# First body of a Mamba-and-FFN layer kernel: spline weights by paired matmuls, and a new order of the work behind them

### What does this kernel compute?

```python
def spline_reconstruct(control_points, out_size, in_size):
    n = out_size * in_size
    idx, f = _catmull_rom_grid(control_points.shape[0], n)      # t = linspace(0, n_ctrl - 1, n); i = floor(t); f = t - i
    p0, p1, p2, p3 = (control_points[idx[0]], control_points[idx[1]], control_points[idx[2]], control_points[idx[3]])
    f2 = f * f
    f3 = f2 * f
    w = 0.5 * (2.0 * p1 + (p2 - p0) * f + (2.0 * p0 - 5.0 * p1 + 4.0 * p2 - p3) * f2 + (3.0 * p1 - p0 - 3.0 * p2 + p3) * f3)
    return w.reshape(out_size, in_size)

def _L0_ffn_ref(hidden_states, gate_cp, up_cp, down_cp):
    gate_w = spline_reconstruct(gate_cp, INTER, HIDDEN)         # INTER 1024, HIDDEN 256
    up_w = spline_reconstruct(up_cp, INTER, HIDDEN)
    down_w = spline_reconstruct(down_cp, HIDDEN, INTER)
    gate = jnp.einsum('bsh,ih->bsi', hidden_states, gate_w)
    up = jnp.einsum('bsh,ih->bsi', hidden_states, up_w)
    return jnp.einsum('bsi,hi->bsh', silu(gate) * up, down_w)

def _L0_attn_ref(hidden_states, in_proj_w, conv_w, conv_b, A_log, dt_bias, D, norm_w, out_proj_w):
    proj = hidden_states @ in_proj_w.T
    gate, hBC, dt = jnp.split(proj, [INTER, INTER + CONV_DIM], axis=-1)   # 512, 768, 32 heads
    # causal depthwise conv of 4 taps over hBC, silu, split into xs, B, C
    # dt = softplus(dt + dt_bias); chunked state-space scan with decay exp(A dt)
    # y = (Y_diag + Y_off + D xs) * silu(gate); RMS norm; y @ out_proj_w.T
...
xn = _layernorm(x, axis=-1)                                     # x: (2, 2048, 256)
x = x + _L0_attn_ref(xn, ...) + _L0_ffn_ref(xn, ...)
```

### Which lines change?

- The spline matmuls of gate and up alternate and take the two halves of TensorE's rows (partitions 0 to 63 and 64 to 127); down comes behind them. Before, all main units used the lower half and the corrections the upper one.
- The basis is written by ScalarE in 16 activations of 129 columns over all partitions, not by GpSimd in two multiplications.
- VectorE normalizes the input ahead of the chain that shifts the coefficients, and takes over the high part of the input projection's weights from ScalarE.
- SyncE stores gate and up, then loads both, then stores and loads down.
- The slots of the first body have a new order: SP (the spline) is an item of its own; DT, X0, X1 and X2 stand ahead of gate's transposes, X3 ahead of up's. DT, LOG, SCAN and DECAY sit in later slots, since the order has changed.
- The pattern in `segr` is written by ScalarE in a slot of its own (PAT), with the output weights behind it; GpSimd sets `segl` once gate's transposes are done.

```diff
...
 FILL_ALONE = dict(enumerate([
-    ("T", 0), ("DT", 0), ("X", 0), ("W", "gate"), ("W", "up"), ("X", 1), ("GU", 0), ("C", 0), ("GU", 1),
-    ("W", "down"), ("X", 2), ("DN", 0), ("GU", 2), ("C", 1), ("X", 3), ("DN", 1), ("C", 2), ("GU", 3), ("X", 4),
-    ("GU", 4), ("DN", 2), ("C", 3), ("X", 5), ("DN", 3), ("C", 4), ("GU", 5), ("C", 5), ("DN", 4), ("GU", 6),
-    ("Z", 0), ("Z", 1), ("DN", 5), ("Z", 2), ("GU", 7), ("DN", 6), ("Z", 3), ("DN", 7)]))
+    ("T", 0), ("SP", 0), ("DT", 0), ("X", 0), ("X", 1), ("X", 2), ("W", "gate"), ("X", 3), ("W", "up"), ("GU", 0), ("X", 4),
+    ("C", 0), ("GU", 1), ("X", 5), ("C", 1), ("W", "down"), ("DN", 0), ("GU", 2), ("PAT", 0), ("DN", 1), ("GU", 3), ("C", 2),
+    ("Z", 0), ("DN", 2), ("GU", 4), ("C", 3), ("DN", 3), ("Z", 1), ("C", 4), ("GU", 5), ("C", 5), ("DN", 4), ("Z", 2),
+    ("GU", 6), ("DN", 5), ("Z", 3), ("GU", 7), ("DN", 6), ("DN", 7)]))
 FILL = {True: FILL_SSD, False: FILL_ALONE}
...
-DT_SLOT = {True: 1, False: 1}
-LOG_SLOT = {True: 9, False: 4}
-SCAN_SLOT = {True: 13, False: 12}
-DECAY_SLOT = {True: 15, False: 14}
+DT_SLOT = {True: 1, False: 2}
+LOG_SLOT = {True: 9, False: 12}
+SCAN_SLOT = {True: 13, False: 17}
+DECAY_SLOT = {True: 15, False: 19}
 SPLIT_SLOT = 18
...
-def spline_unit(n):
-    if n == SPLINE_UNITS - 1:
-        return slice(P // 2, P), 0, RPP * 16
-    return slice(0, P // 2), 512 * n, min(512 * n + 512, WROW)
+SPLINE_ORDER = ([(i, n) for n in range(SPLINE_UNITS) for i in (0, 1)] + [(2, n) for n in range(SPLINE_UNITS)])
+FIX = SPLINE_UNITS - 1
+def spline_half(i, n):
+    return 3 * (n == FIX) + i
+def spline_cols(n):
+    return 512 * n, min(512 * n + 512, WROW)
+def spline_evac(m):
+    i, n = SPLINE_ORDER[m]
+    return sum((k == FIX) == (n == FIX) for _, k in SPLINE_ORDER[:m + 1])
+def spline_last(i):
+    return spline_evac(SPLINE_ORDER.index((i, FIX - 1)))
...
-        raw_w = {"gate": gz[:, :, :].rearrange("p a b -> p (a b)"),
+        raw_w = {"gate": basis[:, 0:NSAMP // P],
                  "up": raw_in[:, :, :].rearrange("p a b -> p (a b)")[:, 0:NSAMP // P],
...
-            for i, kind in enumerate(KINDS):
+            def store_w(i, kind):
                 sp.wait_ge(sm[f"spline_{kind}"], 1)
                 sp.dma_start(w_dram[i].rearrange("(p j r) -> p j r", p=P, r=SEG), wv[i][:]).then_inc(sm[f"st_{kind}"], 16)
+            def load_w(i, kind):
                 sp.wait_ge(sm[f"st_{kind}"], 16)
-                if kind == "up":
+                if kind == "gate":
+                    sp.wait_ge(sm["spline_psum"], len(SPLINE_ORDER))
+                elif kind == "up":
                     sp.wait_ge(sm["in_low"], 1)
+                    sp.wait_ge(sm["in_dt"], 1)
                 wide = FFN if kind == "down" else HID
                 rows = w_dram[i][0:NSAMP].rearrange("(b p h) -> p b h", p=P, h=wide)
                 sp.dma_start(raw_w[kind].rearrange("p (n h) -> p n h", h=wide), rows).then_inc(sm[f"ld_{kind}"], 16)
+            store_w(0, "gate")
+            store_w(1, "up")
+            load_w(0, "gate")
+            load_w(1, "up")
+            store_w(2, "down")
+            load_w(2, "down")
...
                     sp.wait_ge(sm["y_off"], NQ * s)
+                else:
+                    sp.wait_ge(sm["w_trans"], len(W_GROUPS))
                 for n in range(8):
...
                 else:
-                    sp.wait_ge(sm["pattern"], 5)
+                    sp.wait_ge(sm["pattern"], 1)
+                    sp.wait_ge(sm["minus_set"], 4)
                 for n in range(4):
...
                     last = nc.tensor.transpose(psum[W_BANKS[0]][:, i * P:(i + 1) * P],
-                                               pcoef[:, i, :, :, :].rearrange("p a b c -> p (a b c)"), ident[:])
+                                               pcoef[:, 2 * i:2 * i + 2, :, :].rearrange("p a b c -> p (a b c)"), ident[:])
                 last.then_inc(sm["poly_t"], 1)
                 pe.wait_ge(sm["poly_t_ready"], 1)
-                pe.wait_ge(sm["basis_ready"], 2)
-                for i in range(3):
-                    for n in range(SPLINE_UNITS):
-                        m = SPLINE_UNITS * i + n
-                        if m >= len(W_BANKS):
-                            i0, n0 = divmod(m - len(W_BANKS), SPLINE_UNITS)
-                            if n0 == SPLINE_UNITS - 1:
-                                pe.wait_ge(sm["spline_dve"], i0 + 1)
-                            else:
-                                pe.wait_ge(sm["spline_act"], (SPLINE_UNITS - 1) * i0 + n0 + 1)
-                        rows, c0, c1 = spline_unit(n)
-                        nc.tensor.matmul(psum[W_BANKS[m % len(W_BANKS)]][:, 0:c1 - c0], pcoef_t[rows, i, :],
-                                         basis[rows, c0:c1], start=True, stop=True).then_inc(sm["spline_psum"], 1)
+                for m, (i, n) in enumerate(SPLINE_ORDER):
+                    if m >= len(W_BANKS):
+                        i0, n0 = SPLINE_ORDER[m - len(W_BANKS)]
+                        pe.wait_ge(sm["spline_dve" if n0 == FIX else "spline_act"], spline_evac(m - len(W_BANKS)))
+                    half = spline_half(i, n)
+                    rows = slice(P // 2 * (half % 2), P // 2 * (half % 2) + P // 2)
+                    bank = psum[W_BANKS[m % len(W_BANKS)]]
+                    if n == FIX:
+                        pe.wait_ge(sm["basis_ready"], RPP)
+                        moving = basis[rows, :].rearrange("p (j r) -> p j r", r=SEG)[:, :, 0:16]
+                        result = bank[:, 0:RPP * 16].rearrange("p (j r) -> p j r", r=16)
+                    else:
+                        c0, c1 = spline_cols(n)
+                        pe.wait_ge(sm["basis_ready"], (c1 - 1) // SEG + 1)
+                        moving, result = basis[rows, c0:c1], bank[:, 0:c1 - c0]
+                    nc.tensor.matmul(result, pcoef_t[rows, half // 2, :], moving, start=True,
+                                     stop=True).then_inc(sm["spline_psum"], 1)
...
                 if kind == "gate":
-                    pe.wait_ge(sm["spline_act"], 3 * (SPLINE_UNITS - 1))
+                    pe.wait_ge(sm["spline_act"], 3 * FIX)
                     pe.wait_ge(sm["spline_dve"], 3)
...
+            def basis_columns():
+                act.wait_ge(sm["power_ready"], 1)
+                for j in range(RPP):
+                    nc.scalar.activation(basis[:, j * SEG:(j + 1) * SEG], power[:], ACT.Identity,
+                                         scale=seg_of[:, j:j + 1]).then_inc(sm["basis_ready"], 1)
             def spline():
...
                                      ACT.Copy).then_inc(sm["poly_t_ready"], 1)
+                for m, (i, n) in enumerate(SPLINE_ORDER):
+                    if n == FIX:
+                        continue
+                    flat = wv[i][:, :, :].rearrange("p a b -> p (a b)")
+                    c0, c1 = spline_cols(n)
+                    act.wait_ge(sm["spline_psum"], m + 1)
+                    nc.scalar.activation(flat[:, c0:c1], psum[W_BANKS[m % len(W_BANKS)]][:, 0:c1 - c0],
+                                         ACT.Copy).then_inc(sm["spline_act"], 1)
                 act.wait_ge(sm["ld_in"], 16)
-                nc.scalar.activation(win_h[:], raw_in[:], ACT.Copy).then_inc(sm["in_high"], 1)
                 nc.scalar.activation(wdt[:], raw_in[:, :, NIN - R3:NIN - R3 + HEADS], ACT.Copy).then_inc(sm["in_dt"], 1)
-                for i in range(3):
-                    flat = wv[i][:, :, :].rearrange("p a b -> p (a b)")
-                    for n in range(SPLINE_UNITS - 1):
-                        m = SPLINE_UNITS * i + n
-                        rows, c0, c1 = spline_unit(n)
-                        act.wait_ge(sm["spline_psum"], m + 1)
-                        nc.scalar.activation(flat[:, c0:c1], psum[W_BANKS[m % len(W_BANKS)]][:, 0:c1 - c0],
-                                             ACT.Copy).then_inc(sm["spline_act"], 1)
-            def out_weights():
                 act.wait_ge(sm["ld_const"], 16 * N_CONST)
                 nc.scalar.activation(a_neg[:], alog[:], ACT.Exp).then_inc(sm["set_act"], 1)
+            def out_weights():
                 act.wait_ge(sm["ld_out"], 16)
...
                     if not B:
-                        spline()
-                        out_weights()
+                        basis_columns()
+                elif kind == "SP":
+                    spline()
+                elif kind == "PAT":
+                    act.wait_ge(sm["own_ready"], 1)
+                    nc.scalar.activation(segr[:].rearrange("p q f (j l) -> p (q f) j l", j=4),
+                                         bass.AP(own, 0, [[5 * REP - 3, P], [0, 2 * NQ], [1, 4], [0, P]]),
+                                         ACT.Copy).then_inc(sm["pattern"], 1)
+                    out_weights()
                 elif kind == "NT":
...
+            for t in range(NQ):
+                normalize(0, t)
```

(69 more changed lines are left out.)

### What does the profiler show before the change?

One profiled execution on the slowest core, in us unless ns is written; L12 is line 12 of the kernel. 1 busy time (PEld: TensorE's weight loads), 2 busy tenths in 40 slices (PEclk: granted clock), 3 DMA queues, 4 the chain that ended last, 5 costly groups with the idle time before them and its releaser, 6 DMA issues.

```text
span 866.4 us, 14498 instructions
## 1 busy us (share of the span) xinstructions
PE 784.4 (91%) x5307; PEld 546.3 (63%) x5369; DVE 628.0 (72%) x975; ACT 533.1 (62%) x1029; POOL 297.6 (34%) x329
## 2 busy tenths in 40 slices
PE   0969989999999999999999999999999999999775
PEld 0458865668566775668566775667566775667334
DVE  7536647877778768777778768777878768767665
ACT  0456358753977468754877468754877458754782
POOL 4352124512443134512443034512453035412442
PEclk9989999999999999999999999999999999999998
DMA  4162300030201220030201220030201310040100
GB/s 155 49 214 75 46 25 2 8 56 4 75 4 31 33 73 1 9 55 5 74 3 29 36 73 2 9 55 4 74 3 26 41 50 1 9 55 5 50 1 24
DMA packets 33526, 33.42 MB, mean 39 GB/s; under 512 B 11312, under 2 KB 28464, under 8 KB 33072
## 3 DMA queue, kind: packets, MB, share of 16 engines
q1 hardware_dynamic: 33456, 32.50, 16.3%
HBM read 23.81 MB, written 8.68 MB: 37 GB/s over the span
## 4 chain that ended last, share of the span: by engine, by line
PE 65%; DVE 14%; ACT 9%; issue 6%; DMA 3%; POOL 2%; another core or an unknown queue 1%; SPq 0%; DVEq 0%; ACTq 0%; POOLq 0%
PE ps L558 26%; PE ps L580 17%; PE ps L618 7%; PE ps L599 4%; DVE lm L385 3%; ACT lm L923 3%; PE ps L762 3%; PE ps L754 2%; ACT lm L925 2%; DVE acc L1096 2%; DMA spline_w<-wv 1%; PE ps L626 1%; DVE y L1084 1%; DVE res L1201 1%
## 5 line engine op out<-in xcount | busy, mean ns | idle before, releaser
L385 DVE TENSOR_TENSOR lm<-lm,gm 128x512 f32<-128x512 f32 x200 | 157.8, 792 | 88.4 <-ACT lm L925 88.2
L923 ACT ACTIVATE lm<-ps 128x512 f32<-128x512 f32 x256 | 151.4, 592 | 101.4 <-PE ps L599 63.0
L925 ACT ACTIVATE lm<-lm 128x512 f32<-128x512 f32 x256 | 161.6, 631 | 8.0
L618 PE MATMUL ps<-lm,xpad 128*32 128x128 f32 x2048 | 107.9, 285 | 26.0 <-DVE y L1084 15.1
L1096 DVE SCALAR_TENSOR_TENSOR acc<-pre,cw,acc 128x512 f32<-128x512 f32 x144 | 119.7, 831 | 15.1 <-ACT halo L876 15.0
L580 PE MATMUL ps<-wdn,inter 128*128 128x256 f32 x512 | 121.7, 380 | 0.7
L558 PE MATMUL ps<-xnt_h,wgu_h 128*128 128x512 f32 x256 | 111.2, 434 | 10.6 <-DVE gz L1140 10.6
L385 POOL TENSOR_TENSOR lm<-lm,gm 128x512 f32<-128x512 f32 x56 | 75.5, 1348 | 129.1 <-ACT lm L925 128.8
L618 PEld LDWEIGHTS ps<-lm,xpad 128*32 128x32 f32 x2048 | 41.3, 108 | 106.7 <-issue 78.3
L832 ACT ACTIVATE th<-ps 128x512 f32<-128x512 f32 x96 | 56.9, 592 | 83.2 <-PE ps L558 79.9
L580 PEld LDWEIGHTS ps<-wdn,inter 128*128 128x128 f32 x512 | 96.3, 190 | 13.7 <-issue 1.4
(11 more groups left out here) (177 smaller groups left out, 1283.5 us busy)
## 6 DMA issues: line engine op xcount, KB each, us to landing
e_sb<-e_rows SPq DMA_DIRECT2D x64, 128.0 KB, 5.0
xin<-in_hidden_states SPq DMA_DIRECT2D x16, 256.0 KB, 3.9
res<-in_hidden_states SPq DMA_DIRECT2D x16, 256.0 KB, 3.0
out<-res SPq DMA_DIRECT2D x16, 256.0 KB, 2.5
spline_w<-wv SPq DMA_DIRECT2D x3, 1032.0 KB, 8.9
segl<-a_parts SPq DMA_DIRECT2D x96, 8.0 KB
segr<-a_parts SPq DMA_DIRECT2D x96, 8.0 KB
raw_in<-in_in_proj_w SPq DMA_DIRECT2D x1, 1376.0 KB, 6.9
```

The source lines that it names most:

```text
L385: return eng.tensor_tensor(slot, slot, gm[:, k // G, :].unsqueeze(1).broadcast_to([P, 4, P]), ALU.mult)
L618: last = nc.tensor.matmul(py[32 * j:32 * j + 32, (g // 2) * P:(g // 2 + 1) * P], xpad[:, q % 2, head(g, j), :], lm[:, k % 4, j * P:(j + 1) ...
L923: nc.scalar.activation(slot, pseg[k % 2][:], ACT.Relu).then_inc(sm["seg_read"], 1)
L925: nc.scalar.activation(slot, slot, ACT.Exp, scale=-1.0).then_inc(sm["l_ready"], 1)
```

### How long did it take before?

| quantity | value |
|---|---|
| time, median of 3 runs | 873.55 us (870.5 to 873.84) |
| profiled execution, its own time | 868.14 us |
| span of the profiled execution | 866.4 us |
| TensorE busy | 784.4 us (91%) |
| VectorE busy | 628.0 us (72%) |
| ScalarE busy | 533.1 us (62%) |
| GpSimd busy | 297.6 us (34%) |
| granted TensorE clock, mean | 0.989 |

### Faster or slower?

The kernel now needs 1.1% less time.

The changed kernel takes 859.33 us (median of 6, 858.37 to 863.61), the kernel before 870.45 us beside it (6 runs, 868.6 to 873.84): 11.1 us less by the medians. The ratio is 0.9888, 95% interval 0.9862 to 0.9914, so about 1.1% faster.

The account below looks back on a forecast made before the run. Only the first body changes: a serial path binds it to about 62 us, then TensorE, busy to 113. Savings of 16 to 17 us, less 1 to 3 for ScalarE and 0 or 1 for decay rows: 14 us faster, 859.5 us, range 852 to 868.

Parts of the forecast that it names:

- The spline starts 3 to 4 us earlier: First body, before the spline: VectorE's 3.70 us multiplication beside GpSimd's basis writing should take about half a microsecond.
- The spline takes 15 to 16 us and ends near 36 us: First body's spline matmuls, 21.9 us before: paired halves need about half their time, saving 6 us; end 36, not 46.
- The 6.74 us of waiting for up's load are filled: Behind the spline: gate and up return near 44 to 46 us, by when TensorE has done DT and three conv blocks.
- What the front gains comes off the end: First body, 62 to 113 us: TensorE is busy without a gap, so serial-path savings shorten it if nothing else takes over.
- ScalarE's pattern costs 1 to 3 us: Dense part: pattern and output weights add some 5 us to ScalarE, may hold projection banks, giving 1 to 3 us back.
- The decay rows are just hidden: Second body's decay rows start later in the order, through one queue: taken as just hidden, or 1 us.

### Why the prediction came out right, and where its sum was wrong

**Main cause.** The 11 us come from TensorE's spline matmuls in pairs on the two halves of its rows. With the units put back into their old order, matrix by matrix, and everything else as changed, the second body started at 116.67 us, as before the change (116.78; with the pairs 105.56), and the kernel took 873.9 us beside 868.71 us for the kernel before (ratio 1.003, 1.0003 to 1.0057). So the other changes by themselves brought nothing at the second body, though the spline started 6.0 us earlier with them too: the first FFN matmul came 5.5 us earlier, with 2.8 us more of the projections done, and waits and slow restarts behind it took that back.

The pairs work in two ways. A pair takes 1.71 us, as long as one unit alone. And during the pairs the clock rose to its higher level, so that the last matrix's single units took 0.86 us; unpaired, a large unit took 1.71 us throughout 20 us of unbroken work. The spline takes 12.1 us with pairs and 19.8 us without, 7.7 us apart. In these two traces some 4 to 4.5 us of that are overlap (at the same pace of 1.71 us, the fifth and sixth large result were taken from 23.56 us on with pairs, the sixth at 28.09 us without) and some 2.5 us the clock (from the first to the last large result of the last matrix 2.58 us, not 5.12). Another 2.1 us were lost between the spline and the first FFN matmul, where the projections began at the lower clock too (the DT projection took 1.93 us, not 1.08), and 1.2 us behind it.

What the clock would be worth without any pair is open. With TensorE kept busy ahead of an unpaired spline, the traced execution fell back to the lower clock at once (granted 0.50) and gained nothing, but ten executions scattered from 856.05 to 874.11 us. By an estimate from its mean clock (0.989), the fastest hardly had the lower level throughout its spline, and it is below every execution of the changed kernel (858.37 us and more). So a clock that is up may be worth as much as the pairs; the pairs brought it up in every trace in which they stood.

The Trainium skill, "TensorEngine Tiling (Array Packing)", Key Properties, says that different tiles of the array can execute in parallel. Here the trace agrees: two 64-row units in 1.71 us.

**The spline starts 3 to 4 us earlier: right in mechanism, too small.** It started 6.0 us earlier. The VectorE multiplication that took 3.70 us beside GpSimd's writing of the basis took 0.45 us. With the basis given back to GpSimd it took 3.59 us again, the spline started 2.4 us later, the second body 3.3 us later, and the kernel took 861.5 us. The Trainium skill, "SBUF — State Buffer", "SBUF: two separate sides", gives a reason: a GpSimd operation that reads SBUF and a VectorE operation with two inputs in SBUF contend for one pair of ports, and the loser waits for the whole instruction. The trace agrees, 3.59 us against 0.26 us. What I had left out: VectorE began its coefficients at 6.0 us, not at 8.25, since the steps that wait for a transfer now stand behind them; and the normalizing and transposing of the input, which stood between the finished coefficients and the spline, now stand ahead, so that this stretch took 2.6 us, not 4.5 (15.5 to 18.0 us, before 19.5 to 24.1).

**The spline takes 15 to 16 us and ends near 36 us: too slow.** It took 12.1 us and ended at 30.1. I had halved gate and up and left down at 1.71 us a unit. The traced 1.71 us was itself a symptom, twice what the unit takes at the higher clock (0.86).

**The 6.74 us of waiting for up's load are filled: this step failed.** Gate and up were forecast back at 44 to 46 us and came at 38.7 and 42.2 us, mostly because of the earlier spline. But the stretch from the end of the spline to the first FFN matmul took 18.3 us, where it had taken 17.8 (46.0 to 63.8 us), and all that was gained in it is two more conv blocks done, 2.8 us of work: 2.3 us net, not 6.74. TensorE's waits for transfers in it shrank from 6.5 to 2.5 us, but it now waited 4.2 us for VectorE, which had the taps of these conv blocks and the low parts of the weights to make. Storing and loading gate and up one by one cost 3.0 us at the first FFN matmul and 1.7 us at the second body. Filling the wait with three conv blocks was worth some 2 us: behind the transposes they moved the second body by 2.2 us and the median not at all.

**What the front gains comes off the end: this step failed too.** The first FFN matmul came 15.4 us earlier (63.8 to 48.4), with 2.8 us more of the projections done ahead of it (four conv blocks of 1.40 us in front of it, not two). That is 18.2 us (6.0 by the spline's start, 9.9 by its length, 2.3 in the stretch behind it), and 11.2 arrived. The missing 7.0 us lie in a part that I took, from the profile before, as free of gaps for TensorE. It was that only while the front was slow. TensorE now waited 3.7 us for the down weights, behind a conv block and a table load on ScalarE, and restarted at the lower clock after each of its two longest gaps (granted 0.59 from 48 to 52 us, 0.62 from 64 to 68): 6 matmuls in 2.7 us, not 1.4, and after the second gap the down block and 12 matmuls in 6.4 us, not 4.5. The restarts make 3.2 us, with the wait 6.9. With one FFN block put ahead of the down block that had to wait, the wait shrank to 0.9 us, the slow stretch behind it all but went, and the second body started 5.1 us earlier, 4.1 of them gained here; the kernel took 856.6 us.

**ScalarE's pattern costs 1 to 3 us: it cost nothing.** ScalarE was taken from 69.3 to 74.5 us, and TensorE worked through from 63.8 to 102 us. The step looked at the right engine and at the wrong item. **The decay rows are just hidden: right.** The last of their transfers was issued at 95.5 us, 10 us ahead of the second body.

So 859.5 us was forecast and 859.33 us measured, but the agreement to 0.2 us is luck. The gain was forecast as 14 us off a median of 873.55 us (3 runs); six runs of the kernel before gave 870.45 us, and the gain is 11.1 us. Its sum was 16 to 17 us at the front less 1 to 4 behind it; it came out as 18.2 less 7.0, and within the front savings that were too small by some 6 us, at the start and the length of the spline, stood against one that was too large by 4.4 us, at the waiting.

### What carries over to other kernels?

A matmul that takes twice its usual time in one stage is a clock to be raised before it is work to be cut: here half-height matmuls kept TensorE busy for 20 us and never raised it, and pairing them did both at once. A stretch without gaps in the profile before is so only at the pace of what feeds it: when the front gets faster, look for the next item on each feeding engine (here a table load and four evacuations on ScalarE) and put independent matmuls ahead of the one that needs it. The two gaps of about 4 us were paid some 1.4 times, in the wait and in a slow restart.

### What did the runs show of the hardware?

- The granted clock in the windows reads 1.00 from the start on, also while a spline unit takes 1.71 us and, by the 0.86 us that it takes later, the clock must be at its lower level; in the kernel with extra matmuls ahead of the spline, the same 1.71 us stand beside a granted 0.50. Ahead of the first rise, the length of a known matmul tells the level, and the column does not.
- The moment within the pairs at which the clock rose was not the same in the four traces that have the same TensorE work up to there (the changed kernel, and those with another order of the trips, of the FFN block and of the conv blocks): the spline started at 18.0 to 18.1 us and ended between 29.1 and 30.1 us.
- A busy TensorE can fall to the lower level: in the kernel with the extra matmuls it did so within the first of the units that use 64 of the 128 rows, after a gap of 1.3 us. In the kernel with the basis given back to GpSimd, the first matmuls behind a wait of 3.0 us started every 0.23 us, and from 51.4 us on, with TensorE busy, every 0.43 us.
